# A hybrid block of a long convolution, a selective scan and two feed-forward layers: the second stage's work laid into other slots of a batch's scans

## The diff under test

Only the slot tables of the second stage change. The instructions, their buffers and their semaphores stay; what moves is the place of a piece in its engine's order. `moment` is a layernorm's sums on VectorE, `scale` its reciprocal root and shift on GpSimd, `apply` the normalisation on ScalarE, `turn` its transposition on TensorE and `split` the lower digits of the result on VectorE (0 for the layernorm ahead of the scan, 1 for the one ahead of the feed-forward layer). `down` is the feed-forward layer's last product, `residual4` what empties it; `z` turns y back, `skip` adds xh * D, `gate_y` multiplies by silu(z). `shift0` and `shift1` are read by nothing.

```diff
-             z=(10, 20, 28, 36), out=(38, 38, 38, 41), turn1=47, gate=(49, 50, 55, 55, 56, 56), up=(57, 59, 59, 60, 62, 62),
-             down=(63, 63, 64, 65))
-ACT_AT = dict(apply0=-26, turned0=-26, put_in=(-23, -22, -22, -22, -21, -21, -19, -19), put_conv=(-16, -16, -15, -12), silu=-12,
-              pre=(-9, -8, -2, 1), b=-5, exp=(-9, -6, -2, 2), log=(-7, -4, -1, 4), copy=(9, 19, 26, 33), apply1=46, turned1=50,
+             z=(10, 19, 28, 36), out=(38, 38, 38, 41), turn1=46, gate=(49, 50, 55, 55, 56, 56), up=(57, 59, 59, 60, 62, 62),
+             down=(63, 63, 65, 66))
+ACT_AT = dict(apply0=-26, turned0=-26, put_in=(-22, -22, -22, -22, -21, -21, -19, -19), put_conv=(-16, -16, -15, -12), silu=-12,
+              pre=(-9, -8, -2, 1), b=-5, exp=(-9, -5, -2, 2), log=(-7, -4, -1, 4), copy=(9, 19, 26, 33), apply1=46, turned1=50,
               gate=(53, 53, 58, 58, 60, 60), silu_g=61, onep=(-9, -5, -1, 4))
-POOL_AT = dict(scale0=-26, fix=(-6, -3, 2, 7), du=(-2, -1, 11, 18), scale1=45, gate_y=(16, 24, 33, 40))
-DVE_AT = dict(moment0=-32, shift0=-28, pads=-24, delta=(-6, -3, 1, 8), skip=(13, 21, 30, 38), residual=(39, 40, 40, 43), moment1=43,
-              shift1=48, hidden=(61, 61, 62, 62, 63, 63), residual4=(66, 66, 68, 69), lost=(-9, -5, -2, 3), split=(-26, 50))
+POOL_AT = dict(scale0=-27, fix=(-6, -3, 1, 7), du=(-1, -1, 12, 20), scale1=46, gate_y=(15, 25, 32, 39))
+DVE_AT = dict(moment0=-29, shift0=-22, pads=-26, delta=(-6, -3, 1, 8), skip=(13, 21, 30, 38), residual=(39, 39, 40, 43), moment1=43,
+              shift1=45, hidden=(61, 62, 62, 62, 63, 63), residual4=(66, 66, 68, 69), lost=(-9, -5, -2, 3), split=(-26, 51))
```

## The program it belongs to

```python
x = x + long_conv(_layernorm(x))     # projection, two FFT convolutions with gates
x = x + ffn(_layernorm(x))           # first stage ends here
x = x + mamba(_layernorm(x))         # second stage
x = x + ffn(_layernorm(x))

def mamba(x):                        # DI = 512, 16 states
    xh, z = split(x @ W_in + b_in)
    xh = silu(short_conv(xh) + conv_b)
    Bmat  = (xh @ W_x + b_x)[..., 16:]
    delta = softplus(xh @ W_dt + b_dt)
    # h = exp(delta * A) * h + delta * B * xh, over 512 steps; y = sum of h over the states
    y = (scan(delta, Bmat, xh) + xh * D) * silu(z)
    return y @ W_out + b_out

def ffn(x):                          # 768 hidden
    return (silu(x @ wg.T) * (x @ wu.T)) @ wd.T
```

## The kernel as it stood

| | |
|---|---|
| time, median of 3 runs | 2951.19 us (2950.71 to 2952.18) |
| the profiled execution's own time | 2950.44 us |
| its span | 2948.6 us |
| granted TensorE clock, mean | 0.968 |
| TensorE matmul busy | 2713.1 us, 92% |
| VectorE busy | 2388.8 us, 81% |
| GpSimd busy | 1848.3 us, 63% |
| ScalarE busy | 1532.5 us, 52% |
| the 512 scans (L1687) on VectorE | 1154.8 us, 2277 ns each |
| the 512 drives (L1453) on GpSimd | 1232.3 us, 2422 ns each |

### Profiler output for the unedited kernel

The page is one execution under the profiler, slowest core; times in us unless marked ns, Lnnn a source line. Parts: engine busy times, 40 slices in busy tenths (PEclk is TensorE's granted clock), DMA queues, the critical chain, the costliest instruction groups (busy, mean ns, idle before and its releaser), DMA issues. The chain is left out here.

```text
span 2948.6 us, 38421 instructions
## 1 busy us (share of the span) xinstructions
PE 2713.1 (92%) x13060; PEld 2062.4 (70%) x13060; DVE 2388.8 (81%) x2579; ACT 1532.5 (52%) x2392; POOL 1848.3 (63%) x1048
## 2 busy tenths in 40 slices
PE   6899998999899877999999999999999999999978
PEld 5677777777777655676676766776767766667766
DVE  6888888888887268888888888888888988888882
ACT  3122212221221266767668677677686686776761
POOL 3333333324333078878887888878787878887890
PEclk8899999999999888999999999999999999999989
DMA  4000000000000011021021020110210210201100
GB/s 128 8 20 24 14 14 28 14 14 14 28 15 8 29 72 65 1 80 65 15 80 65 15 80 28 53 66 15 79 66 15 80 65 16 78 17 64 58 15 15
DMA packets 58240, 120.12 MB, mean 41 GB/s; under 512 B 8018, under 2 KB 35668, under 8 KB 58068
## 3 DMA queue, kind: packets, MB, share of 16 engines
q1 hardware_dynamic: 57268, 116.85, 11.1%
q10 hardware_dynamic: 800, 1.08, 0.1%
HBM read 100.62 MB, written 17.30 MB: 40 GB/s over the span
## 5 line engine op out<-in xcount | busy, mean ns | idle before, releaser
L1453 POOL TENSOR_TENSOR drive<-b_all,du 128x1024 f32<-128x1024 f32 x512 | 1232.3, 2422 | 222.9 <-DVE state L1687 221.4
L1687 DVE TENSOR_TENSOR_SCAN state<-pd,drive 128x1024 f32<-128x1024 f32 x512 | 1154.8, 2277 | 193.8 <-ACT pd L1248 151.2
L1248 ACT ACTIVATE pd<-delta,a_neg 128x511 f32<-128x511 f32 x1024 | 661.1, 683 | 184.5 <-DVE state L1687 183.9
L789 PEld LDWEIGHTS py<-ident,state 128*128 128x128 f32 x4096 | 476.6, 144 | 166.8 <-issue 84.2
L789 PE MATMUL py<-ident,state 128*128 128x128 f32 x4096 | 532.1, 279 | 58.7 <-DVE state L1687 51.9
L1412 POOL TENSOR_TENSOR prod<-prod 128x512 f32<-128x512 f32 x128 | 236.1, 1870 | 459.3 <-DVE prod L1606 459.3
L1207 ACT COPY quarters_in<-pc 128x512 f32<-128x512 f32 x64 | 37.5, 586 | 411.1 <-PE pc L658 411.1
L954 PE MATMUL pm<-xh,w_dt 128*128 128x512 f32 x512 | 231.7, 596 | 1.8 <-ACT xh L1277 1.8
L926 PE MATMUL pm<-m_hidden,tap_diag 128*128 128x512 f32 x512 | 227.7, 592 | 0.0
L1073 PE MATMUL pm<-wd,m_hidden 128*128 128x256 f32 x768 | 174.5, 381 | 17.8 <-DVE x_back L1730 16.9
L1606 DVE TENSOR_TENSOR prod<-quarters_in,spec 128x1024 f32<-128x1024 f32 x128 | 176.6, 1421 | 0.0
(11 more groups left out here) (165 smaller groups left out, 4881.9 us busy)
## 6 DMA issues: line engine op xcount, KB each, us to landing
b_all<-b_mid SPq DMA_DIRECT2D x128, 512.0 KB, 7.2
x_in<-in_L_attn_a_x SPq DMA_DIRECT2D x16, 512.0 KB, 3.9
x_mid<-x_res SPq DMA_DIRECT2D x16, 512.0 KB, 2.8
m_norm<-x_mid SPq DMA_DIRECT2D x16, 512.0 KB, 3.9
x_back<-x_mid SPq DMA_DIRECT2D x16, 512.0 KB, 3.9
out_x<-x_back SPq DMA_DIRECT2D x16, 512.0 KB, 2.9
tap_diag<-in_L_attn_a_filter_time ACTq DMA_DIRECT2D x1, 1024.0 KB, 6.9
hidden<-in_L_attn_b_W_in SPq DMA_DIRECT2D x1, 1024.0 KB, 4.8
```

The lines of the kernel that those rows point to most:

```text
L789: mm = nc.tensor.matmul(ps_y[:, t * P:(t + 1) * P], state[u % STATES][:, j, t * P:(t + 1) * P], ident[:], start=(g == 0 and j == 0 and t = ...
L1248: e = nc.scalar.activation(decay[u % 2][:, j, 1:], delta[:, k, 1:], ACT.Exp, scale=a_neg[:, k, n:n + 1])
L1453: nc.gpsimd.tensor_tensor(drive[u % DRIVES][:], b_all[:, g * GN:(g + 1) * GN, :], du[:, k, :].unsqueeze(1).to_broadcast([P, GN, L]), ALU.m ...
L1687: nc.vector.tensor_tensor_scan(state[u % STATES][:].rearrange("p g n -> p (g n)"), decay[u % 2][:].rearrange("p g n -> p (g n)"), drive[u ...
```

## On the chip

Run time went down by 2.2%.

The changed kernel takes 2888.48 us (2886.32 to 2889.25), the kernel before 2951.26 us (2950.71 to 2952.18): ratio 0.9783, 95% interval 0.9772 to 0.9795. That is 62.8 us less, faster than the low end of the range (2898 us).

The account below looks back on a forecast made before the run. TensorE was taken to set the second stage's pace, leaving about 4.5 us a batch to win; 2.1 us gained less 0.3 charged gave 1.8 us times 15 batches, 27 us, so 2925 us, range 2898 to 2952.

Parts of the forecast that it names:

- TensorE's idle time sets the limit: Second stage: TensorE, busy 111.16 of 115.70 us, sets the pace; its idle time, about 4.5 us a batch, is all to win.
- the three gaps of TensorE in units 1 to 6: Units 1 to 6: 3.14 us of TensorE's idle time, waiting for VectorE, which has no pause; the change acts there.
- the moves fall on work of TensorE and change nothing: The other moves, outside the gaps of units 1 to 6, fall where TensorE has work; no gain counted.
- the down products one unit later only move their gap: Down products one unit later, sums in unit 3: by itself this only moves TensorE's gap to scan 4.
- 2.17 us for the sums: VectorE's layernorm sums, unit 3: with GpSimd waiting, one instruction's 2.33 us becomes 0.16 us; 2.17 us fall away.
- 0.96 us for the last gated y: GpSimd's last gated y comes one unit earlier, ahead of drive 8, and takes TensorE's 0.96 us gap.
- both overlap on the path: The 2.17 us of the sums and 0.96 us of the gated y overlap, counted as 2.1 us a batch.
- the sum of 1.8 us a batch: Net gain forecast per batch: 2.1 us won against some 0.3 us charged; times 15 batches, 27 us.
- moving the sums sets VectorE free: Sums to unit 3, scale behind drive 5: VectorE loses the 2.17 us stall; scans 4 to 6 come as much earlier.
- The charge of 0.3 us for the later split and the later hidden product: Counted against the gain: the later split and later second hidden product may hold TensorE by some 0.3 us.

## Afterwards

### Why the prediction was right in its direction and too small

**The main cause.** In units 0 to 7 of a batch TensorE waited for VectorE, whose small instructions (a layernorm's sums and the softplus) were held until a GpSimd instruction under way had ended, and for one product of GpSimd, the last gated y, that came one drive too late. Five table entries, four of them GpSimd's and one VectorE's, gave 49.8 of the change's 62.8 us (2901.42 us against 2951.18): the sums behind scan 3, their scale behind drive 5, the third softplus correction behind drive 1, the third gated y behind drive 0 and the last behind drive 7. They are not the only set that does it: the changed kernel with sums and scale put back kept 48.4 us of gain (2904.28 us against 2952.65), for its other moves cut what the sums lost from 2.2 and 4.4 us in alternate batches to 1.0 and 3.1.

**That TensorE's idle time sets the limit: right in its number, not in what it counts.** I had said that 4.5 us a batch could be won at most. A batch fell from 116.11 to 111.80 us, 4.31 us. But TensorE's idle time in one batch fell by only 3.36 us (4.54 of 115.70 us before, 1.18 of 112.00 after); the rest is busy time, 19.9 us less over the whole span (2713.1 to 2693.2) for the same 13060 products. A removed stall gave back more than the idle time shown for it, and why was not tested.

**That the three gaps of TensorE in units 1 to 6 (for the bank of the down product, for a scan, for the last gated y) are the place: right as far as it went.** The stretch from the sum of unit 0 to that of unit 7 gave 3.6 of the 4.2 us a batch that TensorE's sums of the states show, laid side by side. Another 0.52 us fell away at unit 29, where I had said that the moves fall on work of TensorE and change nothing.

**That the down products one unit later only move their gap: right.** Alone they gave 2952.16 against 2952.65 us, and the wait for the bank (13.2 us in 1120 us of the trace) came back as a wait for scans (7.2 to 20.3 us). In the changed kernel, with the products put back, the time was 2888.23 us.

**The step that failed first: how I joined the terms.** I took 2.17 us for the sums and 0.96 us for the last gated y, said that both overlap on the path, and counted 2.1 us. They do not overlap. With the last gated y alone one drive earlier the kernel won 16.8 us, with sums, scale and correction 16.6 us, with all four 35.1 us. The wait for the gated y comes behind the end of scan 6 and moves with it: in the kernel before TensorE begins the sum of unit 6 when scan 6 is done (0.06 us later), and the gated y is ready 3.28 us after that (means of eight batches). With sums and scale alone moved, scan 6 came 0.59 us sooner in its batch, the gated y 0.48 us sooner, and TensorE's gap before it stayed (8.5 us before, 9.5 after, in 1120 us of the trace). Only its own move, behind drive 7, brought it to 1.94 us, and then TensorE no longer waited. The gated y was worth 1.21 us and not 0.96, the idle time in the trace, because TensorE's busy time in that stretch fell too (9.29 to 9.03 us in one batch). Taken together, the sum of 1.8 us a batch lacked 1.0 for the overlap, 0.5 for the sizes of the two terms, 0.3 for a charge that was not there and 0.5 at unit 29, which come near the 4.2 us measured.

**The second: the size of the stall, from one batch.** My 2.17 us were one instruction of one batch. Every second batch in the middle of the stage had three long ones. From the timeline before:

```profile
2090.58 1.36 DVE L118 TENSOR_TENSOR m_merged<-m_stats 128x4 f32<-128x4 f32 x1
2091.94 1.24 DVE L120 TENSOR_TENSOR m_merged<-m_stats 128x4 f32<-128x4 f32 x1
2093.21 2.28 DVE L122 SCALAR_TENSOR_TENSOR m_merged<-m_merged 128x4 f32<-128x4 f32 x1
```

Against 0.17 us each that is 4.4 us, and the mean of the eight middle batches is 3.3 us.

**The third: that moving the sums sets VectorE free.** I credited the whole stall to the pair of sums and scale. The pair alone removed the stall from the sums and won 8.3 us in all, because the step size behind scan 1 then waited up to 1.8 us for a GpSimd correction and took 2.3 us beside a drive. So it is luck that the stretch up to sum 6 gave 2.38 us in the end, near my 2.17: the two moves that I credited with it gave 0.59 of it alone. With the third gated y moved as well the small instructions were held less long (the step size took 1.57 us in the mean instead of 1.88, the remainder 1.07 instead of 1.21); the last of these, one GpSimd entry, was worth 16.2 us (2917.65 to 2901.42 us). Putting 2.70 us of work back at the sums of the changed kernel cost 2.4 us a batch, which shows that the chain through VectorE is the limit there; the longer instructions were eight more statistics whose results nothing reads, and the kernel took 2928.03 us. So the mechanism was right, its reach was wrong: the small products of GpSimd that I did not follow decide when each drive falls.

**The charge of 0.3 us for the later split and the later hidden product: not there.** After the change TensorE's list of waits has none for either, and its stretch from sum 14 to sum 28 is 0.15 us shorter than before.

**What stays open.** The 0.52 us at unit 29 was there in every run that took something out of the changed kernel, and in none that added up to five entries to the kernel before. In the traces the wait of TensorE for ScalarE's step-size copy (L1051, 1.7 us in 1120 us, in alternate batches) is gone, and scan 27 ends 10.84 us ahead of the start of sum 28 instead of 9.11; which of the remaining entries does it, perhaps the second gated y, the second exponential or the step inputs, was not run alone. Another 0.34 us between sums 0 and 6, the difference between the five entries and the whole change, is as open.

**How this fits a rule of the Trainium skill.** The Trainium skill, in "SBUF — State Buffer", section "Who interferes with whom", says that a VectorE instruction with two SBUF inputs contends with a GpSimd instruction that reads SBUF, and that the second to issue fully blocks until the first is done. The trace agrees, instruction by instruction. All VectorE instructions of the second stage that were ever long read two SBUF tiles: L118, L119, L120, L122 and L125 of the sums (up to 2.4 us against 0.17), the step size L1711 (0.66 to 2.85 us) and the remainder L1707 (0.66 to 1.69 us). It also goes the other way, at a smaller price: 65 of the 512 drives took over 2.5 us (up to 2.87, against 2.34 at least), and all 65 began while such a VectorE instruction was under way. Of the instructions on these lines 100 took over 0.2 us more than their short time in the kernel before, and each of them ended within 0.15 us of the end of a GpSimd instruction, or its own short time after one; none of the other 180 lay inside the time of a GpSimd instruction. And the ones with one SBUF input, or one and a PSUM bank, never were:

```profile
L1687 DVE TENSOR_TENSOR_SCAN state<-pd,drive 128x1024 f32<-128x1024 f32 x512 | 1154.8, 2277 | 193.8 <-ACT pd L1248 151.2 <-PE py L789 20.1 <-issue 16.5
L1716 DVE SCALAR_TENSOR_TENSOR xh<-xh,d_skip,pm 128x512 f32<-128x512 f32 x64 | 46.9, 732 | 3.1 <-PE pm L817 3.1
L123 DVE TENSOR_SCALAR m_moments<-m_merged 128x4 f32<-128x4 f32 x32 | 5.2, 164 | 0.0
```

These are groups of the kernel before (busy us, mean ns of one, idle time before); after, the three means are 2279, 727 and 165 ns. Read with this rule, it is the layernorm's sums and the softplus on VectorE that care where the drives lie; the scans, which carry the load, do not.

### What to carry to other kernels

Where one engine's long instructions make another's short ones wait, an order table of the one is an order table of both: list the short instructions that can be held, and see what the other engine is doing at each of their new places, not only at the old one. Look at several periods before taking a stall's size from a row, above all in a loop that holds two batches. And where a second wait of the limiting engine moves along with what ended the first, as here, the two gains add and do not overlap.

### What the runs showed of the hardware that was not expected

A row of small VectorE instructions can be held again and again while GpSimd works without a pause. GpSimd's timeline beside the three long instructions shown above:

```profile
2089.55 2.37 POOL L1453 TENSOR_TENSOR drive<-b_all,du 128x1024 f32<-128x1024 f32 x1
2091.87 1.29 POOL L1462 TENSOR_TENSOR expo<-expo,onep 128x512 f32<-128x512 f32 x1
2093.11 2.36 POOL L1453 TENSOR_TENSOR drive<-b_all,du 128x1024 f32<-128x1024 f32 x1
```

The first long one (L118) ends at 2091.94, as the drive ends (2091.92); one short instruction (L119, 0.16 us) slips through; the second (L120) ends at 2093.18, with the correction; the third (L122) at 2095.49, with the next drive (2095.47). Three instructions on 128 x 4 elements took 4.88 us in all, where a single drive takes 2.4 us.
